# Edge order tested on the input, node features and small weights loaded in the first stage, both scores of a node side by side

**Trace summary.** One profiled execution on the slowest core, in us unless ns is written; L12 is line 12 of the kernel. 1 busy time (PEld: TensorE's weight loads), 2 busy tenths in 40 slices (PEclk: granted clock), 3 DMA queues, 4 the chain that ended last, 5 costly groups with the idle time before them and its releaser, 6 DMA issues. The chain is left out here.

```text
span 4957.7 us, 99763 instructions
## 1 busy us (share of the span) xinstructions
PE 2574.2 (52%) x20868; PEld 2437.7 (49%) x20868; DVE 3061.4 (62%) x11809; ACT 2044.7 (41%) x6317; POOL 3213.1 (65%) x3165
## 2 busy tenths in 40 slices
PE   1565555666655555533123333555446664775666
PEld 1455555565655555533113333555446664675555
DVE  3796666666677777765777664655546664443445
ACT  0208888888956655656332121221212221211101
POOL 0266777777777777772027777777777777777702
PEclk9777777767777777755555556767768887888879
DMA  4364544444444444310145557877846654665543
GB/s 144 92 154 100 124 121 124 123 119 124 111 115 122 122 122 122 108 49 16 59 129 180 171 167 213 260 228 237 246 145 170 170 168 133 194 186 149 169 106 107
DMA packets 434062, 706.27 MB, mean 142 GB/s; under 512 B 77558, under 2 KB 197618, under 8 KB 433613
## 3 DMA queue, kind: packets, MB, share of 16 engines
q1 hardware_dynamic: 258218, 343.64, 26.3%
q0 software_dynamic: 100480, 208.40, 14.9%
q10 hardware_dynamic: 74962, 149.74, 8.7%
HBM read 431.45 MB, written 272.43 MB: 142 GB/s over the span
## 5 line engine op out<-in xcount | busy, mean ns | idle before, releaser
L1752 POOL DMA_INDIRECT slots<-val,idx x1568 | 1632.8, 1041 | 517.9 <-issue 477.1
L839 POOL DMA_INDIRECT gath<-h_table,stage x1568 | 1515.3, 966 | 552.7 <-issue 460.1
L1712 ACT ACTIVATE val<-ps_val,w_lo 128x128 f32<-128x128 f32 x1568 | 432.5, 378 | 1707.1 <-PE ps_val L1672 1636.2
L1243 PE MATMUL ps_w<-spread,gath 128*128 128x128 f32 x3136 | 630.6, 384 | 499.9 <-ACT spread L1165 441.0
L1243 PEld LDWEIGHTS ps_w<-spread,gath 128*128 128x128 f32 x3136 | 587.7, 289 | 523.5 <-issue 522.5
L1229 PE MATMUL ps_pick<-tab,onehot 128*128 128x98 bf16 x9408 | 595.8, 233 | 267.0 <-DVE picked L884 238.3
L1229 PEld LDWEIGHTS ps_pick<-tab,onehot 128*128 128x128 bf16 x9408 | 561.5, 114 | 297.6 <-issue 290.0
L1672 PE MATMUL ps_val<-win,pick 128*128 128x128 f32 x3136 | 514.9, 334 | 337.7 <-DVE pick L1581 336.8
L1672 PEld LDWEIGHTS ps_val<-win,pick 128*128 128x128 f32 x3136 | 497.3, 249 | 349.4 <-issue 349.3
L1682 PE MATMUL ps_red<-back,hi_src 128*128 128x130 f32 x2060 | 394.1, 360 | 508.5 <-DVE hi_src L1596 390.4
L1165 ACT ACTIVATE spread<-spread,alpha,neg_alpha 128x128 f32<-128x128 f32 x1568 | 624.3, 480 | 25.3
(11 more groups left out here) (276 smaller groups left out, 2679.5 us busy)
## 6 DMA issues: line engine op xcount, KB each, us to landing
lo_rows<-lo_src_flat SPq DMA_DIRECT2D x196, 256.0 KB
lo_rows<-lo_dst_flat SPq DMA_DIRECT2D x196, 256.0 KB
drow<-dst_flat SPq DMA_DIRECT2D x196, 256.0 KB
slots<-zero_rows ACTq DMA_DIRECT2D x40, 1048.0 KB
back<-slots SPq DMA_DIRECT2D x99, 393.0 KB
slots<-zero_rows ACTq DMA_DIRECT2D x45, 786.0 KB
back<-slots SPq DMA_DIRECT2D x98, 327.5 KB
slots<-zero_rows ACTq DMA_DIRECT2D x13, 2096.0 KB
```

The source lines that it names most:

```text
L839: pool.indirect_dma_start(gath[:, s, j, :], None, h_table, bass.IndirectOffsetOnAxis(ap=stage[s][:, j:j + 1], axis=0)).then_inc(s_gath[s], 16)
L1243: mm = pe.matmul(ps_w[q][:, 0:W], gath[:, s % RING, j, :], spread[:, q * GT + j, :], start=(j == 0), stop=(j == GT - 1))
L1712: cp = act.activation(val[:, slot, 0:D], ps_val[q][h][:, j, :], ACT.Copy, scale=w_lo[:, bass.ds((first + i * QV) * GT + h * HG + j, 1), 0])
L1752: pool.indirect_dma_start(slots[p], bass.IndirectOffsetOnAxis(ap=idx[q][:, tile:tile + 1], axis=0), val[:, q * GT + tile, :], None).then_i ...
```

**Old kernel.**

| what | value |
|---|---|
| median of 3 executions | 4960.48 us (4955.32 to 4968.74) |
| profiled execution, its own time | 4959.49 us |
| its span in the profile | 4957.7 us |
| TensorE busy | 2574.2 us (52%) |
| VectorE busy | 3061.4 us (62%) |
| ScalarE busy | 2044.7 us (41%) |
| GpSimd busy | 3213.1 us (65%) |
| mean granted TensorE clock | 0.732 |
| first load of the third stage issued | 67.12 us |
| first load of the fourth stage issued | 97.91 us |
| first instruction of VectorE in the edge stage | 199.24 us |

**Reference program.**

```python
h = jnp.maximum(_layernorm(x, axis=-1), 0.0)
# layer 0
h = x @ W                       # x is the normalised h here
e_src = h @ a_src
e_dst = h @ a_dst
raw = leaky_relu(e_src[src] + e_dst[dst], negative_slope=0.2)
alpha = softmax of raw over the edges of one dst
x = x + elu(segment_sum(h[src] * alpha, dst) + bias)
# layer 1
h = jnp.maximum(_layernorm(x, axis=-1), 0.0)
alpha = edge_weight * (concatenate([h[src], h[dst]]) @ weight)
x = x + segment_sum(alpha, src) / max(count(src), 1) + bias
```

**Modification.** The first two stages become one. The order test reads the input's destinations, no longer the padded copy; the loads for it are issued ahead of everything else. The last destination is compared with itself, where the copy had a padded one. ScalarE no longer waits for the test's loads before it issues the node features. The loads of W, a_src, a_dst and the bias move from the fourth stage to the end of the merged stage's queue. The two score tables become one with the two scores of a node side by side, so that each chunk writes its scores with two instructions where it had four; later readers read every second element.

```diff
--- before.py
+++ after.py
@@ -180,11 +180,12 @@
         passes_col = sb(whole, "passes_col", [P, 1])
         rounds = sb(whole, "rounds", [1, 1], I32)
 
+        a_cols = sb(whole, "a_cols", [P, 2])
         to_layer1 = ExitStack()
         src_i = sb(to_layer1, "src_i", [P, T], I32)
         wext = sb(to_layer1, "wext", [P, D + 2])
-        es_tab = sb(to_layer1, "es_tab", [P, NB])
-        ed_tab = sb(to_layer1, "ed_tab", [P, NB])
+        scores = sb(to_layer1, "scores", [P, NB, 2])
+        es_tab, ed_tab = scores[:, :, 0], scores[:, :, 1]
         hi_src = sb(to_layer1, "hi_src", [P, T])
         hi_dst = sb(to_layer1, "hi_dst", [P, T])
 
@@ -192,41 +193,13 @@
         x_sb = sb(xs, "x_sb", [P, NB, D])
 
 
+        s_w = sem("w0_loaded")
         s_copied = sem("edges_copied")
         s_con = sem("constants_loaded")
         s_x = sem("x_loaded")
         s_xz = sem("x_padding_zeroed")
         s_zero = sem("zeros_written")
         s_zt = sem("zero_tile")
-        zs = ExitStack()
-        no_weight = sb(zs, "no_weight", [1, EP - E])
-        block = nc.Block()
-        with block:
-            @block.sync
-            def _(sp):
-                sp.dma_start(con[:], consts).then_inc(s_con, 16)
-                for a, b in ((src_flat, src), (dst_flat, dst), (wgt_flat, weight)):
-                    sp.dma_start(a[0:E].rearrange("(a b) -> a b", a=P // 2),
-                                 b[0:E].rearrange("(a b) -> a b", a=P // 2)).then_inc(s_copied, 16)
-                for a, b in ((src_flat, src), (dst_flat, dst)):
-                    sp.dma_start(a[E:EP].rearrange("(a b) -> a b", b=1),
-                                 b[E - 1:E].partition_broadcast(EP - E)).then_inc(s_copied, 16)
-                sp.wait_ge(s_zt, 1)
-                sp.dma_start(wgt_flat[E:EP].rearrange("(a b) -> a b", a=1),
-                             no_weight[:]).then_inc(s_copied, 16)
-                sp.wait_ge(s_con, 16)
-                sp.wait_ge(s_copied, 96)
-
-            @block.vector
-            def _(dve):
-                dve.memset(x_sb[:, NB - 1, :], 0.0).then_inc(s_xz, 1)
-                dve.memset(no_weight[:], 0.0).then_inc(s_zt, 1)
-        zs.close()
-
-
-
-
-
         rec = [dram(f"rec{k}", (EP, 4), I32) for k in range(3)]
         st = ExitStack()
         EC = 125
@@ -261,17 +234,38 @@
         s_schain = sem("sort_chain")
         s_pos = sem("places_ready")
         s_move = sem("records_scattered")
+        no_weight = sb(st, "no_weight", [1, EP - E])
         block = nc.Block()
         with block:
             @block.sync
             def _(sp):
-                sp.dma_start(this[:], dst_flat[0:E].rearrange("(p m) -> p m", p=EC)).then_inc(s_cmp, 16)
-                sp.dma_start(after[:], dst_flat[1:E + 1].rearrange("(p m) -> p m", p=EC)).then_inc(s_cmp, 16)
+                m = E // EC
+                sp.dma_start(this[:], dst.rearrange("(p m) -> p m", p=EC)).then_inc(s_cmp, 16)
+                sp.dma_start(after[0:EC - 1, :],
+                             dst[1:E - m + 1].rearrange("(p m) -> p m", p=EC - 1)).then_inc(s_cmp, 16)
+                sp.dma_start(after[EC - 1:EC, 0:m - 1],
+                             dst[E - m + 1:E].rearrange("(p m) -> p m", p=1)).then_inc(s_cmp, 16)
+                sp.dma_start(after[EC - 1:EC, m - 1:m],
+                             dst[E - 1:E].rearrange("(p m) -> p m", p=1)).then_inc(s_cmp, 16)
+                sp.dma_start(con[:], consts).then_inc(s_con, 16)
+                for a, b in ((src_flat, src), (dst_flat, dst), (wgt_flat, weight)):
+                    sp.dma_start(a[0:E].rearrange("(a b) -> a b", a=P // 2),
+                                 b[0:E].rearrange("(a b) -> a b", a=P // 2)).then_inc(s_copied, 16)
+                for a, b in ((src_flat, src), (dst_flat, dst)):
+                    sp.dma_start(a[E:EP].rearrange("(a b) -> a b", b=1),
+                                 b[E - 1:E].partition_broadcast(EP - E)).then_inc(s_copied, 16)
+                sp.wait_ge(s_zt, 1)
+                sp.dma_start(wgt_flat[E:EP].rearrange("(a b) -> a b", a=1),
+                             no_weight[:]).then_inc(s_copied, 16)
+                sp.dma_start(wext[:, 0:D], w0).then_inc(s_w, 16)
+                sp.dma_start(a_cols[:, 0:1], a_src.rearrange("(p a) -> p a", a=1)).then_inc(s_w, 16)
+                sp.dma_start(a_cols[:, 1:2], a_dst.rearrange("(p a) -> p a", a=1)).then_inc(s_w, 16)
+                sp.dma_start(bias0_col[:], bias0.rearrange("(p a) -> p a", a=1)).then_inc(s_w, 16)
+                sp.wait_ge(s_copied, 96)
 
             @block.scalar
             def _(act):
 
-                act.wait_ge(s_cmp, 32)
                 act.wait_ge(s_xz, 1)
                 act.dma_start(x_sb[:, 0:NB - 1, :],
                               x[0:(NB - 1) * P, :].rearrange("(b p) f -> p b f", p=P)).then_inc(s_x, 16)
@@ -279,7 +273,9 @@
 
             @block.vector
             def _(dve):
-                dve.wait_ge(s_cmp, 32)
+                dve.memset(x_sb[:, NB - 1, :], 0.0).then_inc(s_xz, 1)
+                dve.memset(no_weight[:], 0.0).then_inc(s_zt, 1)
+                dve.wait_ge(s_cmp, 64)
                 dve.tensor_tensor(fall[:], this[:], after[:], ALU.is_gt).then_inc(s_chk, 1)
                 dve.wait_ge(s_chk, 1)
                 dve.tensor_reduce(falls[:], fall[:], X, ALU.max).then_inc(s_chk, 1)
@@ -289,6 +285,7 @@
 
             @block.tensor
             def _(pe):
+                pe.wait_ge(s_con, 16)
                 pe.wait_ge(s_chk, 2)
                 pe.matmul(ps_s[0:1, 0:1], falls[:], con[0:EC, C_ONES:C_ONES + 1], start=True,
                           stop=True).then_inc(s_flag, 1)
@@ -573,7 +570,6 @@
         ht = [sb(st, f"ht{q}", [P, CW]) for q in range(2)]
         h_out = [sb(st, f"h_out{q}", [P, CB, D]) for q in range(2)]
         w_t = sb(st, "w_t", [P, D])
-        a_cols = sb(st, "a_cols", [P, 2])
         HE = D + 2
         IN_BANK = 3
         FULL = CB // IN_BANK
@@ -581,7 +577,6 @@
         ps_h = [ps(st, f"ps_h{q}", [P, FULL + 1, 512]) for q in range(2)]
         s = norm_sems("n0")
         s["in"] = None
-        s_w = sem("w0_loaded")
         s_wt = sem("w0_transposed")
         s_wtc = sem("w0_transpose_copied")
         s_wa = sem("w0_times_a")
@@ -595,10 +590,6 @@
         with block:
             @block.sync
             def _(sp):
-                sp.dma_start(wext[:, 0:D], w0).then_inc(s_w, 16)
-                sp.dma_start(a_cols[:, 0:1], a_src.rearrange("(p a) -> p a", a=1)).then_inc(s_w, 16)
-                sp.dma_start(a_cols[:, 1:2], a_dst.rearrange("(p a) -> p a", a=1)).then_inc(s_w, 16)
-                sp.dma_start(bias0_col[:], bias0.rearrange("(p a) -> p a", a=1)).then_inc(s_w, 16)
                 sp.sem_inc(s_hfree, 16)
                 table = h_table.rearrange("(b p) f -> p b f", p=P)
                 with sp.Fori(0, NC // 2) as i:
@@ -633,13 +624,13 @@
                         dve.tensor_tensor(h_out[q][:, CB - 1, :], ps_h[q][:, FULL, 0:D],
                                           per_std[:, CB - 1:CB].broadcast_to([P, D]), ALU.mult)
                         at = (i * 2 + q) * CB
-                        for k, tab in enumerate((es_tab, ed_tab)):
-                            dve.tensor_tensor(
-                                tab[:, bass.ds(at, whole_banks)].rearrange("p (a b) -> p a b", b=IN_BANK),
-                                blocks[:, :, :, D + k], by_bank, ALU.mult)
-                            done = dve.tensor_tensor(tab[:, bass.ds(at + whole_banks, 1)],
-                                                     ps_h[q][:, FULL, D + k:D + k + 1],
-                                                     per_std[:, CB - 1:CB], ALU.mult)
+                        dve.tensor_tensor(
+                            scores[:, bass.ds(at, whole_banks), :].rearrange("p (a b) k -> p a b k", b=IN_BANK),
+                            blocks[:, :, :, D:D + 2],
+                            by_bank.unsqueeze(3).broadcast_to([P, FULL, IN_BANK, 2]), ALU.mult)
+                        done = dve.tensor_tensor(scores[:, bass.ds(at + whole_banks, 1), :],
+                                                 ps_h[q][:, FULL, D:D + 2].unsqueeze(1),
+                                                 per_std[:, CB - 1:CB].unsqueeze(2).broadcast_to([P, 1, 2]), ALU.mult)
                         done.then_inc(s_hwc, 1)
```

**Forecast.** Where the change acts, the prediction took transfers and joins between stages, not an engine, as the bound. Gains of 20 + 1 + 3 + 2 = 26 us took 4960.5 to about 4935 us, range 4919 to 4952 us.

**Effect.** The edit hardly moved the run time (-0.21%).

The changed kernel takes 4950.55 us (median of 13 executions, 4944.25 to 4957.99) beside 4960.81 us of the kernel before on the same chip. The ratio is 0.9979 with a 95% interval of 0.9971 to 0.9988: 10 us less, between 6 and 14. It is faster, by less than 0.3%. The forecast was 4935 us: 26 us less than before, of which 10 us came.

A forecast was written before the change was run, and what follows sets the result against it.

The forecast's parts named there:

- The two first stages become one: Merged first stages: one join goes, everything starts near 1 us, and the next stage starts at 47 instead of 67.12 us, 20 us less.
- the tail: End of the old first stage (27 us): its transfers leave the engines nearly idle, so the features (about 22 us) can fill it.
- Starting the features at once: Merged stage: the features no longer wait for the test's loads; everything starts near 1 us, part of the 20 us gain.
- The forecast's warning: Merged stage: features slow small, uneven transfers, end after 67, say 85 us, giving 4975 us; slower by over 0.3%: chance 0.03.
- The transposes of the third stage: Row transposes no longer share the engines with the features' last part: an estimated 1 us less.
- the weights' wait: Projection stage: weights issued at 97.91 us, first used at 101.35 us; that wait, about 3 us, goes.
- The scores: 28 of 56 score products of 0.15 us go, at most 4.2 us; they overlap, so about 2 us less.
- The remaining 4,760 us: The rest of the kernel gets the same work, only earlier; no gain or loss of its own.

**Why the forecast was too low.**

**The two first stages become one: of 20 us forecast 9.55 us came, because the tail was not free room.** The forecast took the merged stage's end so that the next begins at 47 us, 20 us earlier than before, because the features would fill a tail in which the engines are nearly idle. It begins at 57.57 us, 9.55 us earlier. This is the main cause of the miss, and of how little the change brings: the transfers, started together, cost more than the same transfers one after another. The packets of the first stages take 735 us of engine time where they took 581 us, 154 us or 9.6 us of each of 16 engines. A feature packet takes 150 ns and alone 117 ns.

These are the stretches of the kernel before that looked idle (the last three columns are clock, share of the 16 transfer engines that is busy, GB/s):

```profile
12.00:19.00 7.00, 0.00 (x0) 0.00 (x0) 0.00 (x0) 0.00 (x0) 0.00 (x0) 1.00 0.09 1
19.00:27.00 8.00, 0.00 (x0) 0.00 (x0) 0.00 (x0) 0.00 (x0) 0.00 (x0) 1.00 0.00 0
30.00:42.00 12.00, 0.00 (x0) 0.00 (x0) 0.00 (x0) 0.00 (x0) 0.00 (x0) 1.00 0.30 125
```

**Two separate losses lie behind it.** One is the 1,408 four-byte writes of the padding, 88 for each transfer engine. The first two stretches are theirs: the last long packet of the copies ends at 12.98 us, the last four-byte packet at 19.05 us, and the last landing is reported at 26.61 us. The share of 0.09 and then 0.00 counts the 8 ns that the record gives each write, but by an estimate from these times they took 155 ns or more each (13.6 us for 88), most of it unrecorded. Beside the features they slow the features too. With the padding written in one packet for each of the two arrays, the feature packets took 134 ns and the next stage began 6.1 us earlier. The Trainium skill, in "DMA: Bandwidth & Descriptors", section "Queues, rings and completion order", says that each transfer engine takes its queues in turn, packet by packet. The trace agrees with it: with the test's loads spread evenly, 238 feature packets and 240 four-byte ones started between 24 and 26 us. That a four-byte write holds its engine for longer than the 9 ns in its record is inferred from the features' growth: between the two kernels with evenly spread loads, 482 against 366 us of feature packets, 116 us over 1,408 writes, come to an estimated 82 ns for each.

The other loss is the test's loads, 125 and 124 rows of 6,400 bytes. Already before the change they kept 0.30 of 16 engines busy and no more (the third stretch). The Trainium skill, on the same page, section "Why a DMA increments its semaphore by 16 and not by 1", gives the rule: such a load runs on the largest number of engines up to 16 that divides its rows, so 5 and 4 here. The trace agrees: in the changed kernel the last 10 us, 46 to 56 us, have 0.30 of the engines busy, about 5. That those are the engines that serve the test's loads first, and so come last to the copies and features, is inferred: the trace does not name the engine of a packet. With the loads cut at row 112, which divides by 16, and nothing else changed, the test's data was there at 11.47 us instead of 31.65 us and the next stage began 7.4 us earlier.

With both taken away the next stage began at 38.90 us, 18.7 us earlier than in the changed kernel and 28.2 us earlier than before. These 28.2 us are not the merge's alone, as neither edit was tried on the kernel before. By an estimate it would have gained about 18 us from them without any merge: some 13 us as its first stage would end soon after the last long packet at 12.98 us, and 5 us as evenly spread test loads landed 11 us after their issue and its own took 16 us. That leaves some 10 us for the merge. In the kernel with both losses taken away the copies had landed at 19.76 us, and the next stage waited another 17 us for ScalarE's second, small issue, held behind the features until 36.63 us though nothing in that stage reads them. The forecast saw this issue in the kernel before (20.53 us) but gave it no price of its own.

**Starting the features at once was counted as a gain; here it is a loss.** In the changed kernel with only the features' old wait put back they were issued at 20.27 us, and the next stage began at 50.45 us, 7.1 us earlier than without the wait. The forecast's warning that many small and uneven transfers could be slowed named the right mechanism. It set it at an end of 85 us and treated it as an unlikely case; it happened, at a cost of 10.6 us against the forecast 47 us.

**The transposes of the third stage were to gain 1 us from quieter engines, the weights' wait 3 us.** The first did not come: from the third stage's first load to its last VectorE instruction (on passes_f) it is 30.16 us before and 30.27 us after. The second did: from that instruction to the matmul on the weights it is 4.07 us before and 0.67 us after, 3.4 us less. Together 3.3 us.

**The scores were to gain 2 us.** From the matmul on the weights to the edge stage's first VectorE instruction took 97.89 us before and 96.84 us after: 1.05 us. The instructions that went were 0.07 us apart, so 28 of them are 2 us; why only half of that arrives stays open.

**The remaining 4,760 us were to be the same work, only earlier.** The same work it is, but not the same time. At its first instruction the edge stage is 13.89 us ahead of before; the second layer's first load is only 6.57 us ahead (2408.05 against 2414.62 us), and the span ends 10.3 us ahead. The edge stage took 2207.2 us from its first load to the second layer's. In two profiles of the kernel before it took 2199.9 and 2199.1 us, and in five others (the changed kernel with one edit or two more, and the kernel before with parts of the change) 2201.9 to 2210.2 us. So it was longer in all six. With the scores side by side and the weights loaded early as the only changes, 5.4 us were won ahead of the edge stage, 11 us were lost in it, and the kernel's time did not change (ratio 0.9998, 0.9989 to 1.0008).

The loss is in the medians too, where much was won ahead of it: with padding in one packet and test loads spread evenly the edge stage began 32.9 us ahead of before (31.0 us against the second profile), and the median was 22 us shorter, with a 95% interval of 13 to 30 us. For the changed kernel itself the interval, 6 to 14 us, just reaches the 13.9 us of the stage starts, and against the second profile of the kernel before those are 12.0 us; how large its loss is in the median stays uncertain. The late stages scatter by themselves: in the two profiles of the unchanged kernel the stretch from the scatter stage's first load (2556.93 and 2554.28 us) to the last stage's first load (4840.04 and 4831.31 us) differs by 6 us.

Why the edge stage is longer stays open. It is not the reading of the new table: the score tables are last read at 197.20 us, ahead of the stretch, and as fast as before. All of the loss lies inside the loop over the edges, between its first and last load of destinations (1795.7 and 1795.1 us before, 1803.2 us after). Instructions were loaded 196 times in it in both profiles of the kernel before, and 201 or 202 times in all six others, which points to where the instructions lie but does not prove it.

In sum: 20 + 1 + 3 + 2 = 26 us were forecast, 9.55 - 0.1 + 3.4 + 1.05 = 13.9 us arrived at the edge stage, and 10.3 us at the end. The term that failed is the 20 us, and with it the reading of a low busy share as room.

**What to carry to other kernels.**

When transfers that ran one after another are put side by side, add up engine time, not idle time: look at which of them are small writes and which sit on a few engines, since both stretch everything that shares those engines. Cut the rows of a load so that it spreads over all engines, write padding in long packets, and only then start the large load early. A low busy share is not yet room: 1,408 small writes showed a share of 0.09 and then 0.00 and still held a stage for 14 us. Look also at what an issue holds: a small load issued behind a large one can keep its engine, and with it the end of the stage, until the large one is nearly done. And where a saving of a few microseconds lies ahead of a long stage, measure that stage too: it can give the saving back.

**What the runs showed of the hardware.**

- A DMA issue can hold its engine nearly as long as the transfer ahead of it: ScalarE's second, small issue stood 53.32 us behind the first in the changed kernel, 34.59 us with both losses removed, and 20.53 us when the features ran alone. In all eight profiles the third stage's first load came 2.2 to 2.7 us after this issue ended.
- Small writes can land long after their packets are over: in the kernel before the last four-byte packet ended at 19.05 us and the last landing was reported at 26.61 us.
- Packets of different queues in company take longer each even without the small writes: a 6,400-byte packet of the test's loads took 286 ns before, about 390 ns beside the features (388 ns with the padding in one packet and the loads spread evenly) and 300 ns when the features waited.
- The losses of the uneven loads and of the small writes do not add: 7.4 and 6.1 us when one is removed, 18.7 us when both are.
- The start of the third stage is not exact from run to run: 67.12 and 64.47 us in two profiles of the same kernel, where the first stage ended 2.4 us sooner (the test's first load was issued at 27.09 and 24.70 us).
